# A sixteen-block attention with relative positions: TensorE's loop written out, position values in quarters, keys and queries of the next block earlier

**Profile.** One profiled execution on the slowest core, in us unless ns is written; L12 is line 12 of the kernel. 1 busy time (PEld: TensorE's weight loads), 2 busy tenths in 40 slices (PEclk: granted clock), 3 DMA queues, 4 the chain that ended last, 5 costly groups with the idle time before them and its releaser, 6 DMA issues. The chain is left out here.

```text
span 1794.0 us, 54592 instructions
## 1 busy us (share of the span) xinstructions
PE 1420.9 (79%) x20654; PEld 1177.7 (66%) x20655; DVE 1220.6 (68%) x3797; ACT 773.8 (43%) x1433; POOL 437.4 (24%) x453
## 2 busy tenths in 40 slices
PE   5999998378999915777777787777787669999998
PEld 3777776378998914666666666666676546666665
DVE  4777777546666634777868787867776576666665
ACT  2555555223333313444444444444444334554443
POOL 1355454730000033333333333323330000000000
PEclk9999999689999957888988888888899769999999
DMA  2222221362222156555555464545552033333333
GB/s 83 72 70 77 78 69 46 108 76 67 69 68 70 56 109 116 98 99 95 104 94 102 90 105 93 105 85 103 92 102 58 2 100 121 120 106 106 106 120 104
DMA packets 145537, 158.96 MB, mean 89 GB/s; under 512 B 16500, under 2 KB 99444, under 8 KB 145224
## 3 DMA queue, kind: packets, MB, share of 16 engines
q1 hardware_dynamic: 127656, 132.89, 32.6%
q0 software_dynamic: 9248, 19.25, 4.8%
q10 hardware_dynamic: 8448, 4.20, 0.8%
HBM read 112.80 MB, written 43.45 MB: 87 GB/s over the span
## 5 line engine op out<-in xcount | busy, mean ns | idle before, releaser
L1535 PEld LDWEIGHTS c_bank<-c_q_ops,c_k_ops 96*128 96x128 bf16 x4096 | 128.1, 99 | 57.3 <-issue 45.7
L2046 PE MATMUL d_bank<-d_prod,d_w_f 128*128 128x512 f32 x320 | 164.8, 598 | 0.0
L1426 DVE TENSOR_TENSOR c_att<-c_bank,c_pos 32x64 f32<-32x64 f32 x512 | 127.9, 250 | 46.5 <-PE c_bank L1616 21.1
L1535 PE MATMUL c_bank<-c_q_ops,c_k_ops 96*128 96x16 bf16 x4096 | 129.9, 180 | 34.8 <-issue 34.7
L1269 ACT ACTIVATE c_sc<-c_bank 128x512 f32<-128x512 f32 x128 | 76.4, 597 | 182.4 <-PE c_bank L1544 181.6
L971 PE MATMUL e_bank<-w_w,e_hT 128*128 x1152 | 141.9, 277 | 0.2 <-DVE e_hT L928 0.2
L928 DVE TENSOR_SCALAR e_hT<-e_bank,w_b 128x256 f32<-128x256 f32 x288 | 119.3, 477 | 32.5 <-PE e_bank L48 32.5
L1834 ACT ACTIVATE d_hid<-d_bank 128x512 f32<-128x512 f32 x160 | 93.9, 596 | 108.3 <-PE d_bank L48 106.3
L46 PE MATMUL d_bank<-d_xT_h,d_w_h 128*128 128x512 f32 x192 | 137.1, 714 | 0.0
L971 PEld LDWEIGHTS e_bank<-w_w,e_hT 128*128 128x128 f32 x1152 | 136.4, 194 | 0.6 <-issue 0.6
L350 POOL DMA_INDIRECT x_slots<-a_xr,a_slot_i x128 | 125.9, 984 | 36.9 <-issue 35.0
(11 more groups left out here) (343 smaller groups left out, 3595.1 us busy)
## 6 DMA issues: line engine op xcount, KB each, us to landing
d_gate_rows<-d_gate_parts SPq DMA_DIRECT2D x128, 256.0 KB, 5.5
c_k_ops<-c_k_parts SPq DMA_DIRECT2D x96, 256.0 KB
c_q_ops<-c_q_parts SPq DMA_DIRECT2D x96, 128.0 KB, 3.6
e_xs<-x_slots SPq DMA_DIRECT2D x72, 128.0 KB, 2.1
y_slots<-e_y SPq DMA_DIRECT2D x72, 128.0 KB, 1.8
c_k_parts<-c_k_p SPq DMA_DIRECT2D x16, 512.0 KB
a_ctx_f<-in_ctxT SPq DMA_DIRECT2D x16, 256.0 KB, 2.9
x<-in_x SPq DMA_DIRECT2D x16, 256.0 KB, 3.1
```

Source lines behind the costliest of these rows:

```text
L1426: ins = dve.tensor_tensor(att[k * SQ:(k + 1) * SQ, bs, t], out[:, k // 2, :, t], pos[u * SQ:(u + 1) * SQ, :, k, bs].rearrange("p t b -> p ...
L1535: pe.matmul(out[:, b // 2, h, :, b % 2], k_ops[:, par, h, bb * 2 * S:(bb + 1) * 2 * S], q_ops[:, par, h, bb // 2, t0:t0 + QT, bb % 2], sta ...
L2046: pe.matmul(ps_out[par][:], w_f[:, at:at + D], prod[:, b, :], start=u == 0, stop=u == UNITS - 1).then_inc(m["prod_free"], 1)
```

**Starting point.**

| what | number |
|---|---|
| median of the timed runs | 1810.46 us |
| the profiled execution's own time | 1795.95 us |
| its span | 1794.0 us |
| mean granted TensorE clock | 0.907 |
| PE busy over the span | 1420.9 us (79%) |
| DVE busy over the span | 1220.6 us (68%) |
| ACT busy over the span | 773.8 us (43%) |

**Reference program.**

```python
x = x + _L0_xattn_ref(_layernorm(x), ctx_1024, ctx_1024, ...)
x = x + _L0_ffn_ref(_layernorm(x), ...)
x = x + _L1_xattn_ref(_layernorm(x), ctx_1024, ctx_1024, ...)   # the part that is changed
x = x + _L1_ffn_ref(_layernorm(x), ...)

# _L1_xattn_ref: b = 128 batches, T = 64, H = 16 heads of DK = 8
q, k, v = proj(query, Wq, bq), proj(key, Wk, bk), proj(value, Wv, bv)
A = einsum('bhtd,bhsd->bhts', q, k)
Brel = einsum('bhtd,tsd->bhts', q, pos_k)
scores = where(mask == 0, neg, (A + Brel) / sqrt(DK))
attn = where(mask == 0, 0, softmax(scores))
x = einsum('bhts,bhsd->bhtd', attn, v) + einsum('bhts,tsd->bhtd', attn, pos_v)
return x.reshape(b, T, 128) @ Wo.T + bo
```

**Patch.**

- TensorE's program of this phase is written out for all 16 blocks. The other engines keep their loops.
- The position values of a block go from one run of 256 matmuls into four parts of 64: one in the block's own last group, three in the first three groups of the next block. Each needs the exponentials of some groups only. They have a PSUM bank of their own (`ps_p`); the score transposes and the transposed maxima now share one (`ps_t`), and the x transposes go to `ps_z`.
- The first half of the attention over values is issued in the block's own group LAG + 4 instead of the next block's group LAG.
- For the next block the keys are issued ahead of the maxima's transpose in group 1, the x transposes at the end of group 1 instead of group 2, and the queries in group 2 instead of group 3. VectorE's sums of expert outputs and statistics move to group 0, the normalisation to group 1, and the additive mask stays in group 2.
- GpSimd splits the queries before it fetches the rows for the block after.

```diff
 
-        ps_s, ps_t, ps_m, ps_o, ps_z = bank[0:4], bank[4], bank[5], bank[6], bank[7]
...
                     rest(pool, n, 1)
                     third_part(pool, n, 1)
+                    rest(pool, n, 0)
+                    third_part(pool, n, 0)
                     if exists(n + 1):
                         fetch(n + 1)
-                    rest(pool, n, 0)
-                    third_part(pool, n, 0)
 
                 pool.memset(nil[:], 0.0).then_inc(m["cleared"], 1)
...
                             if i == 1:
                                 keys(s + 1)
-                            if i == LAG:
                                 root_of(s + 1)
-                            if i == LAG + 1:
-                                queries(s + 1)
+                                x_high(s + 1)
                         if i == LAG + 2:
                             act.wait_ge(m["v_done"], s + 2)
...
                         if not last and i == LAG:
-                            x_high(s + 1)
+                            queries(s + 1)
                         if not first:
                             if i == LAG:
...
                         out = ps_o[2 * (k % 2) * SQ:(2 * (k % 2) + 1) * SQ, :].rearrange("p (j b t) -> p j b t", j=2, t=S)
                         for u in range(S // QT):
-                            t = slice(u * QT, (u + 1) * QT)
+                            t = slice(u, S, S // QT)
                             ins = dve.tensor_tensor(att[k * SQ:(k + 1) * SQ, bs, t], out[:, k // 2, :, t],
                                                     pos[u * SQ:(u + 1) * SQ, :, k, bs].rearrange("p t b -> p b t"), ALU.add)
...
                         for group in behind(s, i, 2, first):
                             copy_maxima(*group)
+                        if not last and i == 0:
+                            for t in range(TOP):
+                                combine(s + 1, t)
+                            dve.wait_ge(m["summed"], TOP * (s + 2))
                         for group in behind(s, i, 1, first):
                             maxima(*group)
                         if not last:
-                            if i < TOP:
-                                combine(s + 1, i)
+                            if i == 0:
+                                statistics(s + 1)
                             if i == 1:
-                                dve.wait_ge(m["summed"], TOP * (s + 2))
+                                dve.wait_ge(m["taken"], s + 2)
                                 first_part(s + 1, 1)
+                                aggregate(s + 1)
                                 if exists(s + 2):
                                     note(s + 2)
-                            if i == LAG:
-                                statistics(s + 1)
-                                dve.wait_ge(m["taken"], s + 2)
                                 second_part(s + 1, 1)
-                                aggregate(s + 1)
-                                additive_mask(s + 1, 1 - par)
                                 normalise(s + 1)
                                 x_low(s + 1)
+                            if i == LAG:
+                                additive_mask(s + 1, 1 - par)
+                                first_part(s + 1, 0)
                             if i == LAG + 1:
-                                first_part(s + 1, 0)
-                            if i == LAG + 2:
                                 second_part(s + 1, 0)
                         if not first:
...
+                    copy_maxima(NS - 1, GROUPS - 2)
                     maxima(NS - 1, GROUPS - 1)
-                    for i in range(GROUPS - LAG, GROUPS):
-                        copy_maxima(NS - 1, i)
+                    copy_maxima(NS - 1, GROUPS - 1)
...
                     if since(at, 1):
-                        pe.wait_ge(m["max_done"], at)
+                        pe.wait_ge(m["mt_copied"], at)
                     for c in range(QB):
                         ins = pe.transpose(ps_t[:, c * P:(c + 1) * P], sc[:, i % 2, c * P:(c + 1) * P], g.ident[:])
                     ins.then_inc(m["t_done"], 1)
 
                 def max_transpose(s, i):
                     at = GROUPS * s + i
-                    if since(at, 1):
-                        pe.wait_ge(m["mt_copied"], at)
                     pe.wait_ge(m["neg_ready"], at + 1)
-                    pe.matmul(ps_m[0:4 * QB, 0:P], neg_max[:, i % 2, :, :, :].rearrange("p i b h -> p (i b h)"), eye[:],
+                    pe.matmul(ps_t[0:4 * QB, 0:P], neg_max[:, i % 2, :, :, :].rearrange("p i b h -> p (i b h)"), eye[:],
                               start=True, stop=True).then_inc(m["mt_done"], 1)
 
...
-                def position_values(n):
+                def position_values(n, q):
 
                     w = HP // 2 * BPS
-                    for j in range(QT):
+                    pe.wait_ge(m["bank_free"], 4 + GROUPS * n + GROUPS // 2 + q + 1)
+                    if q == 0 and since(n, 1):
+                        pe.wait_ge(m["pos_ready"], n)
+                    for j in range(QT // 4 * q, QT // 4 * (q + 1)):
                         for i in range(2):
-                            for u in range(S // QT):
-                                t = u * QT + j
+                            for u in range(4):
+                                t = 4 * j + u
                                 at = (2 * t + 1 - i) * DP
-                                ins = pe.matmul(ps_z[u * SQ:(u + 1) * SQ, j * w:(j + 1) * w], posv[:, at:at + 2 * DP],
+                                ins = pe.matmul(ps_p[u * SQ:(u + 1) * SQ, j * w:(j + 1) * w], posv[:, at:at + 2 * DP],
                                                 prob[:, i::2, :, t, :], start=j == 0 and i == 0, stop=i == 1,
                                                 skip_group_check=True)
-                    ins.then_inc(m["pos_done"], 1)
+                    if q == 3:
+                        ins.then_inc(m["pos_done"], 1)
...
 
-                def all_weights(n):
-
+                def first_half(n):
+                    pe.wait_ge(m["bank_free"], 4 + GROUPS * n + GROUPS // 2)
+                    pe.wait_ge(m["v_ready"], n + 1)
+                    if since(n, 1):
+                        pe.wait_ge(m["added"], 2 * n)
+                        pe.wait_ge(m["den_ready"], 2 * n)
+                    attend(n, 0)
+
+                def second_half(n):
                     pe.wait_ge(m["bank_free"], 4 + GROUPS * (n + 1))
-
-                def second_half(n):
                     pe.wait_ge(m["added"], 2 * n + 1)
                     pe.wait_ge(m["den_ready"], 2 * n + 1)
...
                         scores(s, par, i)
+                        if not last and i == 1:
+                            if first:
+                                pe.wait_ge(m["q_ready"], 1)
+                            else:
+                                pe.wait_ge(m["res_done"], s)
+                            keys(s + 1)
                         for group in behind(s, i, 2, first):
                             max_transpose(*group)
                         position_scores(s, par, i)
-                        if not last and i == LAG + 1:
-                            pe.wait_ge(m["xT_lo"], s + 2)
                         for group in behind(s, i, 1, first):
                             score_transposes(*group)
-                        if not last:
-                            if i == 1:
-                                if first:
-                                    pe.wait_ge(m["q_ready"], 1)
-                                else:
-                                    pe.wait_ge(m["res_done"], s)
-                                keys(s + 1)
-                        if not first and i == LAG:
-                            all_weights(n)
-                            attend(n, 0)
+                        if not last and i == LAG:
+                            queries(s + 1)
+                        if not first and i < 3:
+                            position_values(n, i + 1)
+                        if not last and i == 1:
+                            pe.wait_ge(m["k_ready"], s + 2)
+                            x_transposes(s + 1)
+                        if not first and i == LAG + 1:
+                            second_half(n)
+                        if i == LAG + 2:
                             if last:
                                 pe.wait_ge(m["res_done"], s)
                             else:
-                                pe.wait_ge(m["k_ready"], s + 2)
-                            position_values(n)
-                        if not last and i == LAG:
-                            pe.wait_ge(m["max_done"], GROUPS * s + LAG)
-                            x_transposes(s + 1)
-                        if i == LAG + 1:
-                            if not last:
-                                if first:
-                                    pe.wait_ge(m["k_ready"], 2)
```

(51 more changed lines are left out.)

**After the run.** Change in run time: +7.2%.

The changed kernel takes 1938.51 us in the median (1937.55 to 1944.9, 4 runs), beside 1808.7 us for the kernel before on the same chip: a ratio of 1.0724 with a 95% interval of 1.0701 to 1.0746. It is 130 us slower. The profiled execution has a span of 1936.8 us against 1794.0 us; this gap is wider, 142.8 us, because the profiled execution of the kernel before (1795.95 us) was quicker than any of its timed runs.

A forecast was written before the change was run, and what follows sets the result against it. The prediction held no engine full in the second attention: TensorE, the fullest, busy about three quarters, the rest stops. Its terms, 20 + 28 + 14 + 5 - 35, gave 32 us saved: 1778 us, range 1742 to 1812.

The forecast's parts named there:

- early chain: Next block's keys to queries: normalised x in 6 to 7 us, TensorE waiting 4 us or more; 35 us lost.
- The shared bank: Score transposes and maxima sharing a bank wait behind VectorE's position additions; already waited for at the subtraction, so no cost counted.
- The loop: TensorE's program in the second attention: writing it out saves some 4 us at each of 5 jumps, 20 us.
- The queries' return: Block starts: queries one group sooner remove the remaining 2 us wait for the scratch store in about 14 blocks, 28 us.
- The tail: End of the second attention: half of the attention done in the last block gives about 5 us.
- The position values: Their 1.80 us middle stop: quarters ask for fewer instructions at a time, saving 1 us a block, 14 us.

**Why the prediction was wrong.**

The forecast was 1778 us, 32 us less, with a range up to 1812 us. The kernel took 1938.51 us.

**The main cause: TensorE was made to wait for VectorE's queue.** It stood 253.0 us in the second attention for two products of VectorE, against 39.3 us before: 135.9 us for the copied maxima (25.5 before) and 117.1 us for the next block's normalised x (13.8 before). The waits for the copied maxima need no early chain. With the next block's normalisation, transposes and queries put back by one group the kernel still took 1916.2 us and stood 153.8 us for them. With TensorE's program written out and nothing else it took 1789.53 us.

**The shared bank: the step that failed most.** The prediction said that the score transposes' new wait for the copied maxima adds nothing, since the subtraction behind them already had it. But ahead of the subtraction TensorE had other work. In the kernel before it made the score transposes from the middle of VectorE's 4.2 us of additions on, then the queries and half of an attention, and first needed the copy behind all of these, 2.5 us after it was done. With one bank for both, the score transposes wait for a copy that stands behind the same additions, in the block read 4.06 us once and 3.39 us again. With the copy taken ahead of or into the additions these waits fell from 135.9 to 29.9 us, and the kernel from 1938.51 to 1893.67 us. They fell by more than the time did, because 60.4 us moved to the next thing that needs the additions, the second half of the attention.

**TensorE's own work had left these places.** The prediction had no term for this. The second half of the attention needs VectorE's additions, and these need the block's last position values. Before, 8.9 us lay between the last position values and the second half, stops included, with the x transposes, a group's scores and the queries in them (1207.25 to 1216.11 us). In the changed kernel the last quarter runs just ahead, and TensorE had 2.1 us of other work left (1029.62 to 1031.69 us) for additions that take 4.4 us. In the same way the first half of the attention and most of the position values no longer stand ahead of the x transposes. With the normalisation, transposes and queries put back by one group TensorE still stood 70.5 us for x, against 13.8 us before. This is read from the traces; no kernel with this work alone put back was run.

**The bank also made a round trip.** VectorE's maxima now wait for transposes that wait for VectorE's copy. Over the run VectorE's idle time for the transposes, ahead of its reduction, is 121.9 us, where the kernel before had 50.7 us.

**The early chain: the mechanism was right, its size was not.** The estimate was 6 to 7 us from the keys' copy to the normalised x, a wait of 4 us or more, and 35 us lost in all. The chain took 9.24 us and the wait was 8.30 us a block, 117.1 us over 14 blocks: 103 us more than before. Two tiny VectorE instructions in it ran beside GpSimd's subtractions and took 2.02 and 2.10 us, where each takes 0.16 us alone: 3.8 us more. With the normalisation ahead of the keys' split the waits fell to 37.9 us, but the kernel only to 1908.37 us.

**The loop: right.** 20 us were forecast for the jumps, and the kernel with the program written out alone took 20 us less (1809.89 to 1789.53 us, 9 to 28 us by its interval). The Trainium skill, in "Runtime: NRT & Kernel Launch", section "Instruction fetch mechanics", says that a taken branch to a target outside the part already loaded breaks the sequential prefetch of instructions and makes the engine wait for a fetch of its target. The trace agrees so far as it can: the stops at the five block starts behind a jump, 30.0 us together, were 1.7 us when the jumps were gone.

**The queries' return: misread.** 28 us were counted for stops of 2 us at the start of each block, taken for the queries coming back from the scratch store. With the program written out and the queries issued as before, the stops at the first scores fell from 35.4 to 11.2 us. At most those 11.2 us were left for sooner queries to save.

**The tail: right.** 5 us were counted for having half of the last block's attention done. From the last score transposes to the last half of the attention TensorE took 12.5 us (1555.63 to 1568.12 us), against 18.6 us before (1407.90 to 1426.47 us).

**The position values: the stops went, the time did not.** In quarters they no longer stop for instructions. The stops without a releaser at the position values, the block's start and its scores fell from 109.5 to 2.9 us, far more than was counted. But TensorE then stood at data waits that were longer. Whether the quarters removed these stops or the long waits hid them was not separated.

**The clock.** PE is busy 1462.9 us instead of 1420.9 us with the same 20654 instructions, at a granted clock of 0.877 instead of 0.907. In the second attention alone it is 595 us at 0.81 instead of 549 us at 0.87. The lower clock is no chance of one execution: it was 0.868 to 0.882 in the four runs of the changed kernel, and 0.888 to 0.901 in seven runs of the kernel before. After the 8.30 us stop the four score transposes took 1.08 us together, against 0.63 us ahead of it. The prediction had no term for it.

**What stays open.** No kernel with the bank shared alone, or with the chain early alone, was run, nor one with both undone. So the 149 us between the written-out kernel and the changed one are not divided exactly. Nor was the position values' or the attention's new place tried alone. What is shown is what each of three edits gives back by itself: the normalisation ahead of the keys' split 30 us, the normalisation, x transposes and queries one group later 22 us, the copy ahead of or into the additions 45 us. The first two raised the waits for the copied maxima, to 172.4 and 153.8 us, so that their sum means little.

**What to carry to other kernels.**

Before a PSUM bank is shared or a wait is moved, look not at whether the wait existed but at what the engine did between the old place and the new one: that work was hiding the other engine. List the waiting engine's work up to the first use of what it waits for, beside the other engine's queue ahead of the release, for the fullest stretch. And where two engines are each busy two thirds of the time, a stop removed at one is easily paid back at the next product of the other, so a sum of removed stops needs the next wait in each place worked out as well.

**What the runs showed of the hardware.**

Two of VectorE's small instructions took as long as the GpSimd instruction that ran beside them. Groups of the second attention, the changed kernel first, then the kernel before (busy, mean ns):

```profile
L59 DVE TENSOR_TENSOR c_rtmp<-c_rstd 128x4 f32<-128x4 f32 x14 | 29.3, 2096 | 0.5
L1340 DVE CAST c_slot_i<-slots 128x8 int32 (+1 forms) x13 | 26.3, 2020 | 0.0
```

```profile
L59 DVE TENSOR_TENSOR c_rtmp<-c_rstd 128x4 f32<-128x4 f32 x14 | 2.3, 164 | 0.5
L1342 DVE CAST c_slot_i<-slots 128x8 int32 (+1 forms) x13 | 2.1, 164 | 0.0
...
L1378 DVE TENSOR_SCALAR k_mask<-c_mask_i 64x512 bf16<-64x512 int32 x14 | 33.1, 2364 | 0.0
```

The two take 2096 and 2020 ns after and 164 ns before. In the block of the changed kernel that was read they begin just after a GpSimd subtraction of 2.12 us and end with it. Before, it was the additive mask that stood there: 2364 ns on average, but 0.55 us in a block of the changed kernel. The order of VectorE's queue decides which instruction pays, and here it became one on the path. The Trainium skill, in "SBUF — State Buffer", section "Who interferes with whom", says that VectorE and GpSimd share a port pair, that casts and instructions with two SBUF inputs can need it, and that the later one blocks for the whole of the other instruction. The trace agrees: with the normalisation moved to where GpSimd was idle, L59 took 0.16 us.

A stop without a releaser need not be one of instructions: 3.68 us ahead of the second half of the attention were given to "issue" by the profile, and ended 0.10 us after the additions that the program waits for.

The stops for instructions follow the place in TensorE's program. In the loop the stop within the 256 position values fell at the same two places in every pass: 110 matmuls were left in one of its blocks and 106 in the other. With the program written out the longest stop came some eight or nine matmuls later in each block: 107, 98, 90, 81, 73, 64, 56, 47, 39, 30, 22, 13 and 5 were left in 13 blocks in a row. The data that these matmuls need are the same in both kernels.
